# The last duo of a window-ratio kernel: other PSUM banks, and ratio, addition and store in two halves

## The diff under test

The last duo's D sums go to S and its N sums to U. Its sum_d waits for ScalarE's reading of S, and its sum_n for ScalarE's reading of U. VectorE writes the last ratio over t2 in PSUM, one pair at a time, adds each pair to x, and SyncE stores each pair by itself.

```diff
+LAST = TOTAL - 1
         def d_bank(n):
-            return S if n < SWAPPED and n % 2 else D
+            return S if n < SWAPPED and n % 2 or n == LAST else D
+
+        def n_bank(n):
+            return U if n == LAST else N
...
-            sp.wait_ge(tail_ready, 1)
-            sp.dma_start(dram_rows(out, last), x_rows(last)).then_inc(stored[0], 16)
-            sp.wait_ge(stored[0], 16 * (BATCH * STEPS // 2 + 1))
+            for i in range(DUO):
+                first = ROWS - DROWS + i * PAIR
+                sp.wait_ge(tail_ready, i + 1)
+                sp.dma_start(out[BATCH - 1, first:first + PAIR, :, :].rearrange("h w c -> w h c"),
+                             x_rows(LAST)[:, i * PAIR:(i + 1) * PAIR, :]).then_inc(stored[0], 16)
+            sp.wait_ge(stored[0], 16 * (BATCH * STEPS // 2 + DUO))
...
             def sum_d(n):
                 pe.wait_ge(us_ready, n + 1)
-                if d_prev(n) >= 0:
+                if n == LAST:
+                    pe.wait_ge(s2_ready, n + 1)
+                elif d_prev(n) >= 0:
                     pe.wait_ge(t1_ready, d_prev(n) + 1)
...
-                    mm = nc.tensor.matmul(D[:, 1, 0:PCOLS], b5d[:, :], of_20, start=True, stop=True)
+                    mm = nc.tensor.matmul(d_bank(n)[:, 1, 0:PCOLS], b5d[:, :], of_20, start=True, stop=True)
...
             def sum_n(n):
                 pe.wait_ge(s2_ready, n + 1)
-                if n:
+                if n == LAST:
+                    pe.wait_ge(us_ready, n + 1)
+                elif n:
                     pe.wait_ge(ratio_ready, n)
...
-                box20(N, s2_of(n), batch(n)).then_inc(n_ready, 1)
+                box20(n_bank(n), s2_of(n), batch(n)).then_inc(n_ready, 1)
...
+            def finish_last():
+                q_of, t1, t2, rows = [pairs(a) for a in (q[:, LAST % Q_RING, :], ratio[:, LAST % RATIO_RING, :])] + [
+                    in_bank(n_bank(LAST)), pairs(x_flat(LAST))]
+                dve.wait_ge(q_ready, LAST + 1)
+                dve.wait_ge(out_ready, LAST - RATIO_RING + 1)
+                nc.vector.scalar_tensor_tensor(t1, in_bank(d_bank(LAST)), -TINY, q_of, ALU.add, ALU.mult)\
+                  .then_inc(t1_ready, 1)
+                dve.wait_ge(n_ready, LAST + 1)
+                nc.vector.scalar_tensor_tensor(t2, t2, TINY, q_of, ALU.add, ALU.mult).then_inc(t2_ready, 1)
+                dve.wait_ge(t1_ready, LAST + 1)
+                dve.wait_ge(t2_ready, LAST + 1)
+                for i in range(DUO):
+                    link(nc.vector.scalar_tensor_tensor(t2[:, i, :], t1[:, i, :], 2.0, t2[:, i, :], ALU.add, ALU.mult))
+                    nc.vector.tensor_tensor(rows[:, i, :], rows[:, i, :], t2[:, i, :], ALU.add).then_inc(tail_ready, 1)
...
-            n = TOTAL - 1
-            quotient(n)
-            dve.wait_ge(ratio_ready, n + 1)
-            nc.vector.tensor_tensor(x_flat(n), x_flat(n), ratio[:, n % RATIO_RING, :], ALU.add).then_inc(tail_ready, 1)
+            finish_last()
```

More of the change, by code:

```diff
@@ L293, in _ @@
                 store(t)
-            last = TOTAL - 1
-            sp.wait_ge(out_ready, last)
-            sp.dma_start(dram_rows(out, last - 1), x_rows(last - 1)).then_inc(stored[1], 16)
-            sp.wait_ge(tail_ready, 1)
-            sp.dma_start(dram_rows(out, last), x_rows(last)).then_inc(stored[0], 16)
-            sp.wait_ge(stored[0], 16 * (BATCH * STEPS // 2 + 1))
+            sp.wait_ge(out_ready, LAST)
+            sp.dma_start(dram_rows(out, LAST - 1), x_rows(LAST - 1)).then_inc(stored[1], 16)
+            for i in range(DUO):
[4 more added lines that the diff above has]
+            sp.wait_ge(stored[0], 16 * (BATCH * STEPS // 2 + DUO))
             sp.wait_ge(stored[1], 16 * (BATCH * STEPS // 2))
```

## The computation

```python
g = group_norm(x)                  # 32 groups of 6 channels, over h, w and the group
s = box_sum(g, axis=2, w=5)        # along w; the window along h is 1
num = box_sum(s * s, 3, 20)        # along the channels, zero-padded
d = box_sum(box_sum(g * g, 2, 5), 3, 20)
denum = d * c0[:, None] * c1[None, :]   # c0, c1: how many inputs each window holds
out = x + nan_to_num(num / denum, nan=1.0)
```

## The kernel as it stood

| | us |
|---|---|
| median of 3 runs | 383.45 (383.27 to 388.59) |
| profiled execution, its own time | 388.08 |
| its span in the trace | 386.4 |
| granted TensorE clock, mean | 0.979 of full speed |

### Profiler output for the unedited kernel

How to read it: one execution, slowest core, us unless ns; L and a number is a source line. 1 busy time by engine, 2 the same in 40 slices (tenths; PEclk the granted TensorE clock), 3 DMA queues, 4 the chain that set the end, 5 groups by cost and what they waited for, 6 DMA issues and landing times.

```text
span 386.4 us, 7863 instructions
## 1 busy us (share of the span) xinstructions
PE 362.7 (94%) x2976; PEld 356.9 (92%) x2976; DVE 296.8 (77%) x608; ACT 273.7 (71%) x384; POOL 249.7 (65%) x168
## 2 busy tenths in 40 slices
PE   1999988999999999999779999999999999999982
PEld 1999988999999999999779999999999999999981
DVE  2999963566679999999953777778887777777774
ACT  1555549998999999987633777777777777777751
POOL 4000053888788888887165788777778777777631
PEclk9999989999999999999986999999999999999998
DMA  8999200578898963222202121122222222222114
GB/s 238 327 328 328 86 2 0 165 240 252 273 289 279 286 217 129 83 84 83 81 0 83 52 79 58 61 81 83 81 83 83 82 83 84 81 85 76 59 60 135
DMA packets 66486, 50.84 MB, mean 132 GB/s; under 512 B 912, under 2 KB 66448, under 8 KB 66448
## 3 DMA queue, kind: packets, MB, share of 16 engines
q1 hardware_dynamic: 66448, 50.34, 42.2%
HBM read 25.17 MB, written 25.17 MB: 130 GB/s over the span
## 4 chain that ended last, share of the span: by engine, by line
PE 82%; DVE 9%; ACT 4%; DMA 2%; issue 2%; POOL 1%; DVEq 0%; POOLq 0%; ACTq 0%
PE N L520 21%; PE S L511 17%; PE U L511 17%; PE D L520 14%; PE N L511 5%; PE S L520 4%; DVE late_triples L660 3%; PE D L561 3%; DMA xs<-x 2%; DVE ratio L768 2%; DVE N L771 2%; ACT xs L446 1%; PE U L604 1%; ACT q L464 1%; DVE ratio L777 1%
## 5 line engine op out<-in xcount | busy, mean ns | idle before, releaser
L354 POOL TENSOR_TENSOR xs<-xs,ratio 128x768 f32<-128x768 f32 x63 | 114.7, 1820 | 65.8 <-DVE ratio L777 65.8
L348 POOL TENSOR_TENSOR xc<-xs,mean_c 128x768 f32<-128x768 f32 x64 | 117.3, 1834 | 47.5 <-DVE mean_c L669 45.5
L768 DVE SCALAR_TENSOR_TENSOR ratio<-D,q 128x768 f32<-128x768 f32 x51 | 48.5, 952 | 48.5 <-ACT q L470 48.5
L771 DVE SCALAR_TENSOR_TENSOR N<-N,q 128x768 f32<-128x768 f32 x64 | 61.5, 960 | 8.5 <-PE N L520 6.4
L777 DVE SCALAR_TENSOR_TENSOR ratio<-ratio,N 128x768 f32<-128x768 f32 x64 | 61.1, 954 | 6.7 <-DVE N L771 0.5
L464 ACT ACTIVATE q<-D 128x768 f32<-128x768 f32 x51 | 41.3, 810 | 29.1 <-PE D L520 19.3
L470 ACT ACTIVATE q<-q 128x768 f32<-128x768 f32 x64 | 54.0, 844 | 2.0
L511 PE MATMUL S<-b,xc 128*128 128x128 f32 x432 | 55.1, 278 | 0.0
L437 ACT ACTIVATE xs<-S 128x768 f32<-128x768 f32 x36 | 29.2, 811 | 35.5 <-PE S L511 35.5
L520 PE MATMUL N<-b_r,xs 128*128 128x138 f32 (+2 forms) x384 | 53.6, 289 | 0.0
L511 PEld LDWEIGHTS S<-b,xc 128*128 128x128 f32 x432 | 52.4, 195 | 0.0
(11 more groups left out here) (87 smaller groups left out, 458.6 us busy)
## 6 DMA issues: line engine op xcount, KB each, us to landing
out<-xs SPq DMA_DIRECT2D x31, 768.0 KB, 3.8
xs<-x SPq DMA_DIRECT2D x8, 1536.0 KB, 15.0
xs<-x SPq DMA_DIRECT2D x16, 768.0 KB, 5.8
out<-xs SPq DMA_DIRECT2D x2, 384.0 KB, 2.6
```

What stands on the lines that cost most here:

```text
L348: nc.gpsimd.tensor_tensor(pairs(xc[:, n % XC_RING, :]), pairs(x_flat(n)), mean, ALU.subtract)\
L354: nc.gpsimd.tensor_tensor(x_flat(n), x_flat(n), ratio[:, n % RATIO_RING, :], ALU.add)\
L768: nc.vector.scalar_tensor_tensor(t1, in_bank(d_bank(n)), -TINY, pairs(q[:, n % Q_RING, :]), ALU.add, ALU.mult).then_inc(t1_ready, 1)
L771: nc.vector.scalar_tensor_tensor(in_bank(N), in_bank(N), TINY, pairs(q[:, n % Q_RING, :]), ALU.add, ALU.mult).then_inc(t2_ready, 1)
```

## On the chip

The kernel needs nearly the same time, 0.49% less.

The changed kernel takes 383.31 us (median of 22 launches, 381.2 upward), the kernel before, launched beside it, 385.13 us (median of 22, 383.23 upward). The ratio is 0.9951, 95% interval 0.993 to 0.9972: 1.9 us less. (One launch of each was disturbed and is out of the comparison.) The gain that was forecast, 1.7 us, came, a little larger; the time that was forecast, 381.7 us, in a range of 381.0 to 382.8, did not. The three launches known ahead had a median of 383.45, and the longer series has 385.13 for the same kernel.

What follows compares the result with a forecast made beforehand. The prediction took the end's dependent chain (D's sums, ScalarE, VectorE, last store) as the bound: 1.1 us from an earlier last addition plus 0.6 from the store, 1.7 us, turns 383.45 into 381.7 us, range 381.0 to 382.8.

Steps and rivals of the forecast that it cites:

- 383.45 becomes 381.7 us: Whole kernel: the 1.7 us saved at its end, taken off the 383.45 us known ahead, gives 381.7 us.
- The last duo's denominator sums would start 1.4 us earlier: TensorE, kernel's end: with D's sums in S the wait for VectorE falls away; they start near 374.7, not 376.08.
- The same 3.36 us from there to t1: Kernel's end: t1 still follows the D sums' start by 3.36 us, so at 378.05; VectorE is free at 377.87.
- VectorE's limit: Kernel's end: the next limit on the gain after TensorE's own order, at 1.55 us against 1.4.
- Four halves cost 0.3 us more than two wholes: VectorE, last ratio and add: four operations of 384 elements take 2.24 us against 1.92, some 0.3 us more with handoffs.
- The last addition would end 1.1 us earlier: VectorE, kernel's end: 1.4 us gained by the earlier sums, less some 0.3 us for the split, leaves 1.1 us.
- Half of the store saves 0.6 us: Last store, 384 KB: half should flow in 0.6 us less, the first pair's half being gone by then.
- The forecast sum for the tail: Kernel's end: 1.1 us from the earlier last addition plus 0.6 us from the halved store, 1.7 us in all.
- N in U adds nothing by itself: Duo 63's N sums in U: ready well before needed, no gain of their own; they only let the sums go early.
- The way to the other side: Kernel's end: half operations cost nearly as much as whole, second store queues at fixed cost; 384.0 us, no chance stated.

## Looking back

### Why the gain was right and the time was wrong

**Main cause.** The change takes 1.9 us from the end of the kernel, because the last duo's sums no longer wait for VectorE and the last store is half as large. Counted from the start of duo 62's numerator sums to the end of the span, the profile shows 13.27 us before and 11.34 after. Of this the banks are worth 1.58 us (measured alone) and the halves with their two stores 0.42 (measured alone).

**The step that failed** was the one from the gain to the time, "383.45 becomes 381.7 us". The prediction took the median of three launches as the kernel's level; launched 22 times, the same kernel has a median of 385.13. It has at least three levels. Of the 79 launches of the kernel before that are compared here, over all series, 29 stood at 383.05 to 383.8, 38 at 384.7 to 385.6 and 12 at 387.9 to 388.8. Two of the three given were by chance on the lowest, and the middle one is the usual. The changed kernel's 383.31 is its middle level, its lowest is 381.2 to 381.8, and 381.7 was a forecast of the latter. The page gave the warning: a profiled execution of 388.08 us and a mean clock of 0.979 beside a median of 383.45, and one of the three launches at 388.59. The range, 381.0 to 382.8, left no room for a step of 1.8 us upward.

**What makes the levels.** At the handover between the images (190 to 210 us) TensorE waits 1.9 us for the second image's late means, which VectorE makes, and, without a filling, 2.0 to 2.7 us for ScalarE's first square of that image. In some launches its granted clock falls to half in or just after one of these waits. Measured on matmuls common to all kernels, from the start of the numerator sums behind the first wait to the start of the denominator sums behind the second, this stretch took 12.25 and 12.26 us in two traces without a fall (launches of 383.03 and 382.59 us, low levels), 13.21 and 13.63 in two with a short fall (383.78 and 383.54, middle levels), and 16.84 in the one with the long fall (388.08, upper level). So the handover is worth 1.0 to 1.4 us of the 1.8 us step from low to middle, and 4.6 of the 4.9 from low to upper.

The rest of the step, 0.5 to 0.9 us, is there before 15 us, and lasts. TensorE's first 12 matmuls take 2.90 us in every trace, about the pace of half clock (12 such matmuls take 1.50 at full clock), though the profile's clock reads 1.00 there. The next 12 take a different time in each; here the halves and two stores alone (low level), then the changed kernel (middle level):

```profile
10.90 1.90 PE L518 MATMUL N<-b,xs 128*128 128x128 f32 x12
...
13.97 1.50 PE L518 MATMUL N<-b,xs 128*128 128x128 f32 x12
```

```profile
11.10 2.32 PE L518 MATMUL N<-b,xs 128*128 128x128 f32 x12
...
14.60 1.50 PE L518 MATMUL N<-b,xs 128*128 128x128 f32 x12
```

The fourth group of 12 starts at 13.97 and 14.10 us in the two low traces, at 14.60 and 14.92 in the two middle ones and at 14.22 in the upper one. The clock also falls between 52 and 58 us, but it does so in all five of these traces and costs the same in each: from TensorE's averages at 50 us to its last sums ahead of the first wait they take 140.2 to 140.3 us. So that fall does not make the levels. It costs 1.2 to 1.3 us, for the one trace without it, that of the changed kernel with 12 and 22 matmuls in the waits, took 138.98.

Filling the two waits with 7 and 11 matmuls put all 12 launches of the changed kernel at 381.43 to 382.5 us, median 381.68, while 11 of 23 launches of the kernel before beside them stood above its low level. That shows the clock at the handover as what separates the levels. The remaining spread of 1.07 us is of the size of the differences at the start; only one of the 12 launches has a trace, so that part is argued, not shown. Why one launch falls at the handover and another does not stays open: the traces without a fall are the two that started earliest, but five traces do not show a cause.

The Trainium skill's page "TensorE: Matmul & The Clock Gate" (Part 1: The HAM clock gate) says that the gate has only a half and a full rate, and that the slow matmuls at a kernel's start differ in number from run to run of the same kernel. The traces agree: at the handover stretches read 0.50 or 1.00, or a mix of both, and the second 12 matmuls of the kernel take between 1.57 and 2.77 us.

**Point by point on the tail:**

- The last duo's denominator sums would start 1.4 us earlier, at the end of TensorE's own work: 1.43 us. Right.
- The same 3.36 us from there to t1 (VectorE's first step on the denominators), with VectorE free just in time: 3.29 us; VectorE's previous operation ended at 375.20, ScalarE's q at 375.24, t1 began at 375.27. Right; the two limits coincide, so nothing more was to be had here from either alone. (The forecast put VectorE's limit at 1.55 us of gain; the rows of the kernel before give 379.44 - 377.87 = 1.57. Measured: 1.50.)
- Four halves cost 0.3 us more than two wholes: 0.25 us. Right, 0.55 to 0.56 us for 384 elements against 0.96 for 768. Where the ratio is written, PSUM or SBUF, does not show. The last addition would end 1.1 us earlier: 1.25.
- Half of the store saves 0.6 us: 0.68 us, landing 2.0 instead of 2.6 us from its issue. Right. The forecast sum for the tail, 1.1 + 0.6 = 1.7 us, came out as 1.25 + 0.68 = 1.93.
- "N in U adds nothing by itself" was wrong as it stood. With the numerator sums put back into N and all else kept, they waited 1.83 us for the duo before, VectorE idled 0.84 us, and the span ended 0.98 us later. The forecast also said that U is what lets the sums go early. That holds for the numerator sums only: with N the denominator sums still started as early (+1.52) and so did t1 (+4.81). 0.98 of the 1.9 us hang on U. Before the change N was 0.6 us early: its sums, in the first line below, ended at 379.69, and VectorE read them at 380.32. Once D came 1.4 us earlier, N was the next limit.

```profile
378.01 1.68 PE L520 MATMUL N<-b,xs 128*128 128x138 f32 x12 [0.33 <-DVE ratio L777]
...
380.32 0.95 DVE L771 SCALAR_TENSOR_TENSOR N<-N,q 128x768 f32<-128x768 f32 x1
```

- The way to the other side, halves as dear as wholes and the second store queued at its fixed cost (384.0 us), did not occur: the halves and two stores alone end the span 0.42 us earlier, and each of the two stores landed 2.0 us from its issue.

The Trainium skill's page "DMA: Bandwidth & Descriptors" (Anatomy of one DMA — SWDGE (gpsimd) path) puts the fixed cost of a transfer on GpSimd's path at about 2.0 us. The stores here are issued by SyncE, and 192, 384 and 768 KB landed 2.0, 2.6 and 3.8 us from their issue. 0.6 us per 192 KB leaves 2.0 - 0.6 = 1.4 us as fixed, so for these stores the measurement decides for the lower figure.

### What to carry to other kernels

Predict the difference and the level apart: where a kernel's clock falls in waits of its own, a few launches do not tell its level, and a clock below that of the fastest launches, or a profiled execution some us above the median, is the sign to look for. Count a tail from an event that both traces have, not from zero: here the spans differed by 4.6 us and the change was worth 1.9. When a wait is taken off one of two inputs that meet, ask how early the other one is; the second bank was worth 0.98 us only because the first had moved its input by 1.4.

### What the hardware showed that was not expected

Waits of 1.9 and 2.65 us on TensorE were enough, in some launches, for a fall to half clock, and the falls were of very different length: about 3.4 us in one trace (193.7 to 197.1), about 10 us in another (200 to 210), though TensorE was busy for most of both. In seven of eight traces the clock also fell for about 3.4 us between 52 and 58 us, 1 to 2 us behind a wait of 1.1 us. Useless matmuls in the two waits at the handover, 4.35 us of them in all (1.73 and 2.62), took the median launch of the changed kernel from 383.31 to 381.68 us (two series of launches), nearly as much as the change studied; the same idea with 12 and 22 matmuls overran the waits and left it at 384.08.
